# Sixty-four-row matmul pairs in a global attention: half-job projections, one-addition evictions, rotary products on GpSimd, and a planner that places the sums

## The diff under test

- The value matmuls and the jobs V, K, Q and W of the attention are done in pairs of 64-row matmuls. A value tile is two such pairs (half 0, half 1), the second one behind a semaphore of the first. Jobs form a chain: eight pairs of matmuls, each of which has the upper 64 rows of the job that ends beside the lower 64 rows of the job that starts. The 64-row sums `s` and the transposes stay at 128 rows.
- A K or Q job leaves PSUM by one addition (the bias); the exchange reads the sum from SBUF. Both rotary products go to GpSimd, which also still adds and squares.
- The planner keeps an estimate of VectorE's and GpSimd's time and starts a job only where its bank and input are planned to be free; up to 8/3 matmul slots a step instead of an even spread. The moves of the sums and the reciprocals are placed one at a time in the steps where VectorE is planned to be free.
- V tiles are spread 3 to each of four pairs. Pair 7 comes last as a whole, with up to 4 slots a step.
- The statistics of a W tile are moved behind all evictions of the step.

```diff
-PAIR_JOBS = [("K", 0), ("K", 1), ("K", 2), ("s", 4), ("K", 3), ...
+STEP, REACH = 1.07, 0.6
+TURNED = 5.5
...
+    def free(self, job, now):
+        t = now * STEP + REACH
+        return (self.bank_free.get(self.bank(job), 0.0) <= t
+                and self.input_ready.get(job, 1e9 if job[0] == "s" else 0.0) <= t)
...
+    def early_work(self, now, paced):
+        t, out = now * STEP, []
+        while self.sums:
+            ready, cost, item = self.sums[0]
+            late = now >= item[3] + 9
+            if paced and not late and (ready > t + 0.3 or max(self.dve, t) + cost > t + STEP + 0.15):
+                break
+            self.sums.popleft()
+            out.append(item)
+            self.dve = max(self.dve, t) + cost
...
     def attention(self):
-        for p in range(NP - 2):
+        self.push("K", 0, 1, 0)
+        for p in range(NP - 1):
+            for c in range(4):
+                if c > 0:
+                    self.push("K", 0, p + 1, c)
+            for c in range(4):
+                self.push("Q", 0, p + 1, c)
+            for c in (4, 5, 6, 7, 0, 1, 2, 3):
+                self.push("s", 0, p + 1, c)
             if p < 4:
-                for t in range(4 * p + 4, min(4 * p + 8, NT)):
+                for t in range(4 + 3 * p, 7 + 3 * p):
                     self.push("V", 0, t, 1)
...
-            self.pairs([(p, j) for j in range(4)], 60, 3)
...
-        for p, j in ((7, 0), (7, 1), (7, 2), (6, 3), (7, 3)):
+            self.pairs([(p, j) for j in range(4)], 8 / 3)
+        for p, j in ((7, 0), (7, 1), (7, 2), (7, 3)):
...
-                self.step(3, qk=u)
+                self.step(4, qk=u)
...
 # GpSimd, K and Q jobs
+                        e.tensor_tensor(m.TA[r % 2], m.TA[r % 2], m.COS[:, cols], ALU.mult).then_inc(s.P_rb, 1)
+                        e.tensor_tensor(m.TB[r % 2], m.TB[r % 2], m.SIN[:, cols], ALU.mult).then_inc(s.P_rb, 1)
+                        e.wait_ge(s.P_rb, 2 * (r + 1))
                         e.tensor_tensor(dst, m.TA[r % 2], m.TB[r % 2], ALU.add).then_inc(s.P_kq, 1)
...
 # TensorE, values
-                for h in range(2):
-                    k = e.matmul(bank(4 + h), m.V[a][i][:, 64 * h:64 * h + 128], P[:, h * 512:(h + 1) * 512],
-                                 start=first, stop=final)
-                k.then_inc(s.T_av, 1)
+                r = 64 * (i % 2)
+                e.matmul(bank(4), m.V[a][i][r:r + 64, 0:128], P[r:r + 64, 0:512], start=first, stop=False)
+                r = 64 - r
+                e.matmul(bank(5), m.V[a][i][r:r + 64, 64:192], P[r:r + 64, 512:1024],
+                         start=first, stop=False).then_inc(s.T_half, 1)
...
+            if half == 1:
+                r = 64 * ((i + 1) % 2)
+                e.wait_ge(s.T_half, u + 1)
+                e.matmul(bank(4), m.V[a][i][r:r + 64, 0:128], P[r:r + 64, 0:512], start=False, stop=final)
+                r = 64 - r
+                e.matmul(bank(5), m.V[a][i][r:r + 64, 64:192], P[r:r + 64, 512:1024],
+                         start=False, stop=final).then_inc(s.T_av, 1)
...
 # TensorE, jobs
+        def tensor_halves(e, ending, starting, m0, m1):
+            if m0 == 0:
+                if ending is not None:
+                    e.wait_ge(s.T_first, plan.firsts[ending] + 1)
+                if starting is not None:
+                    tensor_ready(e, INDEX[starting])
+            for c in range(m0, m1):
+                if ending is not None:
+                    w, x = operands(ending, c)
+                    i = e.matmul(bank(plan.half_bank[ending]), w[64:128, :], x[64:128, :], start=False, stop=c == 7)
+                if starting is not None:
+                    w, x = operands(starting, c)
+                    j = e.matmul(bank(plan.half_bank[starting]), w[0:64, :], x[0:64, :], start=c == 0, stop=False)
...
 # VectorE, K and Q jobs
-                e.scalar_tensor_tensor(m.TA[r % 2], src, bqk[:, b0:b0 + 1], m.COS[:, cols], ALU.add, ALU.mult).then_inc(s.V_ra, 1)
-                e.stream_shuffle(m.TB[r % 2], src, SHUF_SWAP).then_inc(s.V_pj, 1)
+                e.tensor_scalar(m.TA[r % 2], src, bqk[:, b0:b0 + 1], None, ALU.add).then_inc(s.V_pj, 1)
                 e.wait_ge(s.V_pj, evicted[g][1])
-                e.scalar_tensor_tensor(m.TB[r % 2], m.TB[r % 2], bqk[:, b0 + 8:b0 + 9], m.SIN[:, cols],
-                                       ALU.add, ALU.mult).then_inc(s.V_rb, 1)
+                e.stream_shuffle(m.TB[r % 2], m.TA[r % 2], SHUF_SWAP).then_inc(s.V_ra, 1)
```

More of the change, by code:

```diff
@@ L200, in bank @@
             return 4 + self.turn
+        if self.half is not None:
+            return 13 - self.half_bank[self.half]
         return 13 - max(6, self.banks[-1]) if self.banks else 6
@@ L207, in push, with order, choose @@
         self.queue.append((ready, (kind, l, a, b)))
+        self.order()
+    def order(self):
         self.queue.sort(key=lambda j: 0 if j[1][0] in "hX" else 1 if j[1][0] == "o" else 2)
+    def free(self, job, now):
+        t = now * STEP + REACH
+        return (self.bank_free.get(self.bank(job), 0.0) <= t
+                and self.input_ready.get(job, 1e9 if job[0] == "s" else 0.0) <= t)
+    def choose(self, now, paced):
+        heads = [i for i, (ready, job) in enumerate(self.queue) if ready <= now
+                 and (job[0] not in "kq" or job[2] == 0 or 15 in self.normed)
+                 and (job[0] != "W" or job[2] < 4 or self.normed.get(job[2] - 4, now) + 4 <= now)]
+        held = self.hold.get(self.half, 0) > now
+        if not paced:
+            if self.half is not None:
+                return ("two", None)
+            return ("one", heads[0]) if heads else None
+        for kinds in ("sX",) if held else ("sX", "KQ", "VW"):
+            i = next((i for i in heads if self.queue[i][1][0] in kinds), None)
+            if i is not None and self.free(self.queue[i][1], now):
+                return ("one" if kinds == "sX" else "two", i)
+        if self.half is not None and not held and not any(job[0] in "KQVW" and ready <= now + 3 for ready, job in self.queue):
+            return ("two", None)
+        return None
@@ new lines, in early_work @@
+    def early_work(self, now, paced):
[8 more added lines that the diff above has]
+            self.dve = max(self.dve, t) + cost
+            if item[0] == "R" and item[2] == 3:
+                self.pool = max(self.pool, self.dve) + 2.6
+                for h in range(2):
+                    self.later[now + 1 + h].append(("OT", item[1], h))
+        return out
@@ new lines, in late_work @@
+    def late_work(self, s, now):
+        t = now * STEP + STEP
+        for u in s.av:
+            n = self.units[u][0]
+            if self.units[u][3] and self.chunks[n][0] == "g":
+                self.dve = max(self.dve, t) + 1.25
+                self.sums.extend((self.dve, 0.7, ("S", n, k, now)) for k in range(2))
+                self.sums.extend((self.dve, 0.92, ("R", n, k, now)) for k in range(4))
+        for g in s.done:
+            kind = self.jobs[g][0]
+            if kind in "KQ" and len(self.added) > 1:
+                self.dve = max(self.dve, self.added[-2])
+            self.dve = max(self.dve, t) + {"K": 1.4, "Q": 1.4, "V": 1.05, "X": 1.3}.get(kind, 0.68)
+            self.bank_free[self.banks[g]] = self.dve - (0.75 if kind in "KQ" else 0) + 0.2
+            if kind in "KQ":
+                _, _, p, c = self.jobs[g]
+                self.pool = max(self.pool, self.dve) + TURNED
+                self.added.append(self.pool - 1.0)
+                self.input_ready[("s", 0, p, c + (4 if kind == "K" else 0))] = self.pool + 0.2
+        self.dve += sum(0.7 for g in s.done if self.jobs[g][0] == "W")
+        self.dve += sum(1.5 for e in s.ex if e[0] == "G0")
@@ L213, in step @@
         s.tr, s.qk, s.mlp, s.w2, s.nk = tr, qk, mlp, w2, nk
+        paced = qk is not None and self.chunks[self.units[qk][0]][0] == "g"
+        s.early = self.early_work(now, paced)
         while mm > 0:
             if self.open is None:
-                i = next((i for i, (ready, _) in enumerate(self.queue) if ready <= now), None)
-                if i is None or (len(s.done) > 1 and not self.wide):
+                what = self.choose(now, paced)
+                if what is None or (len(s.done) > 1 and not self.wide):
@@ L219, in step @@
                     break
[L220 to L229, removed]
@@ L230, in step @@
-            s.segs.append((g, m0, m1))
-            mm -= 2 if self.jobs[g][0] in "hX" else m1 - m0
+                job = None if what[1] is None else self.queue.pop(what[1])[1]
+                if what[0] == "two":
+                    if job is not None:
+                        self.half_bank[job] = self.bank(job)
+                    self.open = ["two", self.half, job, 0, 8]
+                else:
+                    self.open = ["one", len(self.jobs), None, 0, MM[job[0]]]
+                    self.banks.append(self.bank(job))
+                    self.jobs.append(job)
@@ L232, in step @@
```

(59 more changed lines are left out.)

122 lines of the change are left out of this document (84 added, 38 removed).

## The program it belongs to

```python
q = split_heads(x @ wq_w + wq_b)          # 16 heads x 2048 x 64
k = split_heads(x @ wk_w + wk_b)
v = split_heads(x @ wv_w + wv_b)
q, k = rope(q), rope(k)                   # x1*cos - x2*sin, x1*sin + x2*cos
attn = softmax(einsum('bhqd,bhkd->bhqk', q, k) * 64**-0.5)
y = einsum('bhqk,bhkd->bhqd', attn, v)
x = layernorm(x + y @ wo_w + wo_b)
x = layernorm(x + two_windowed_blocks(x)) # not touched
```

## Where the time went without the edit

| what | us |
|---|---|
| kernel before, median of 2 | 2288.52 |
| the profiled execution, own time | 2287.21 |
| its span, slowest core (cores 2264.0 to 2285.7) | 2285.7 |
| TensorE matmul busy | 2064.7 (90%) |
| VectorE busy | 1140.3 (50%) |
| ScalarE busy | 1124.4 (49%) |
| GpSimd busy | 677.9 (30%) |
| chain that ended last: TensorE / VectorE / ScalarE | 71% / 10% / 5% |
| L1522, exponential of the first attention | 512 times, 551.6 busy, 95.9 idle before |

### One profiled run, no edit

The page is one execution under the profiler, slowest core; times in us unless marked ns, Lnnn a source line. Parts: engine busy times, 40 slices in busy tenths (PEclk is TensorE's granted clock), DMA queues, the critical chain, the costliest instruction groups (busy, mean ns, idle before and its releaser), DMA issues.

```text
span 2285.7 us, 33603 instructions; the slowest of 8 cores (2264.0 to 2285.7 us)
## 1 busy us (share of the span) xinstructions
PE 2064.7 (90%) x10320; PEld 844.3 (37%) x10320; DVE 1140.3 (50%) x1759; ACT 1124.4 (49%) x1340; POOL 677.9 (30%) x558
## 2 busy tenths in 40 slices
PE   5999999999989778787999999997888899999998
PEld 2322222222223333333444444443333344444443
DVE  4565566556647857776422221115677642222454
ACT  2488889888877247675311221225767532121100
POOL 3243244333434564420110002226432011000443
PEclk9999999999999999999999999999999999999999
DMA  8200011300103350244652214423023456221343
GB/s 227 38 8 4 10 24 24 65 10 1 38 29 111 103 157 28 98 103 146 124 103 38 37 19 120 138 93 102 29 97 97 148 120 111 37 38 19 120 166 129
DMA packets 51929, 177.68 MB, mean 78 GB/s; under 512 B 6704, under 2 KB 7088, under 8 KB 49584
## 3 DMA queue, kind: packets, MB, share of 16 engines
q1 hardware_dynamic: 36640, 124.15, 16.0%
q0 software_dynamic: 15120, 51.39, 13.3%
HBM read 184.95 MB, written 41.95 MB: 99 GB/s over the span
## 4 chain that ended last, share of the span: by engine, by line
PE 71%; DVE 10%; issue 6%; ACT 5%; DMA 4%; POOL 2%; SPq 1%; DVEq 0%; ACTq 0%; POOLq 0%
PE PS L1242 23%; PE PS L1257 13%; PE PS L1119 9%; PE PS L1056 6%; PE PS L1162 5%; PE PS L1154 2%; PE PS L1203 2%; PE PS L1175 2%; DMA spill_x<-ARENA 2%; PE PS L1199 2%; PE PS L1209 1%; PE PS L1131 1%; ACT ARENA L1522 1%; DVE ARENA L1431 1%; DVE ARENA L1430 1%
## 5 line engine op out<-in xcount | busy, mean ns | idle before, releaser
L1522 ACT ACTIVATE ARENA<-PS,gbias 128x1024 bf16<-128x1024 f32 x512 | 551.6, 1114 | 95.9 <-PE PS L1057 94.3
L1242 PE MATMUL PS<-ARENA 128*128 128x512 bf16 x2688 | 585.5, 381 | 3.1 <-DVE ARENA L1350 3.1
L1242 PEld LDWEIGHTS PS<-ARENA 128*128 128x128 bf16 x2688 | 263.5, 98 | 320.7 <-issue 7.9
L1595 ACT ACTIVATE ARENA<-PS,b_s 128x512 f32<-128x512 f32 x168 | 115.2, 687 | 465.2 <-PE PS L1242 465.2
L1350 DVE SCALAR_TENSOR_TENSOR ARENA<-PS,b_s,ARENA 128x512 bf16<-128x512 f32 x168 | 125.9, 751 | 426.6 <-ACT ARENA L1595 426.4
L1119 PE MATMUL PS<-ARENA 128*128 128x512 bf16 x1024 | 306.9, 387 | 8.6 <-ACT ARENA L1522 7.4
L1257 PE MATMUL PS<-ARENA 128*128 128x512 bf16 x1408 | 308.2, 380 | 4.4 <-DVE ARENA L1344 4.4
L1056 PE MATMUL PS<-ARENA 64*128 64x512 bf16 x512 | 200.1, 391 | 13.0 <-ACT ARENA L1522 11.7
L1057 PE MATMUL PS<-ARENA 64*128 64x512 bf16 x512 | 200.8, 392 | 0.0
L1257 PEld LDWEIGHTS PS<-ARENA 128*128 128x128 bf16 x1408 | 137.4, 98 | 168.9 <-issue 7.5
L1533 ACT ACTIVATE ARENA<-PS,lbias 128x1024 bf16<-128x1024 f32 x144 | 154.8, 1085 | 52.2 <-PE PS L1074 52.0
(11 more groups left out here) (125 smaller groups left out, 2581.5 us busy)
## 6 DMA issues: line engine op xcount, KB each, us to landing
ARENA<-spill_x SPq DMA_DIRECT2D x80, 512.0 KB, 4.0
spill_x<-ARENA SPq DMA_DIRECT2D x64, 512.0 KB, 2.7
ARENA<-l_w POOLq DMA_DIRECT2D x44, 512.0 KB, 5.3
ARENA<-x SPq DMA_DIRECT2D x32, 512.0 KB, 5.9
ARENA<-l_w POOLq DMA_DIRECT2D x44, 256.0 KB, 8.4
ARENA<-xpos SPq DMA_DIRECT2D x8, 1024.0 KB, 6.8
ARENA<-spill_x SPq DMA_DIRECT2D x32, 256.0 KB, 3.1
out<-ARENA SPq DMA_DIRECT2D x16, 512.0 KB, 2.7
```

The costliest lines, as they stand in the source:

```text
L1242: k = e.matmul(bank(2 * p + ag), m.W1[cc % 4][:, c * 256 + ag * 128:c * 256 + ag * 128 + 128], m.XW[b][:, c, :], start=c == 0, stop=c == 7)
L1522: e.activation(exps(u), bank(2 * (u % 2), 2), AF.Exp, bias=gbias[a % 2][:, b:b + 1], scale=GSCALE).then_inc(s.S_exp, 1)
L1595: e.activation(m.GL[i % 3], bank(2 * mlp_pair(i)[0] + 1), AF.Gelu, bias=b1c[:, NHC + cc:NHC + cc + 1]).then_inc(s.S_gel, 1)
```

## Forecast, written ahead of the run

TensorE was taken to bound the first attention, ScalarE after the change in pairs 0 to 6. Waits of 92.6 - 20 - 15 give 57 us gained, less about 3 in the load stage: 2234 us, range 2206 to 2268.

## On the chip

Change in run time: +0.38%.

The changed kernel takes 2299.44 us (median of 15 runs, 2288.8 to 2570.7) where the kernel before took 2288.03 us beside it (14 runs). Executions in which one die ran at a lower clock are left out of the ratio, which is 1.0038 with a 95% interval of 1.0025 to 1.0050: about 9 us slower. The profiled execution took 2295.94 us, its span is 2294.4 us. (The sums `s` named among the changes are single 128-row matmuls in both kernels.)

A forecast was written before the change was run, and what follows sets the result against it.

The forecast's parts named there:

- In the attention TensorE sets the step, and two changes of row count cost 0.1 us each: First attention: TensorE, not ScalarE, sets the 1.08 us step; each 64/128-row change costs about 0.1 us more, twice a step.
- ScalarE then becomes the bound of pairs 0 to 6 at 1.08 us an exponential; 57 us are gained: Attention, pairs 0 to 6: TensorE needs 0.9 to 1.0 us a step, below the 1.08 us exponential; 57 us gained.
- The term for bursts and chunk ends: Attention: some 15 us of ScalarE's waits remain at chunk ends and bursts; two score buffers absorb part of the bursts.
- The load stage loses about 3 us: Load stage: may lose about 3 us, as a K or Q job holds GpSimd for four operations of up to 1.3 us.
- What ScalarE gains in the attention, the kernel gains: Attention to whole kernel: the 57 us of ScalarE waits removed was counted as kernel time gained, without a separate argument.
- GpSimd fits into a pair: Attention: GpSimd then needs roughly 50 of 70 us a pair, which still fits.
- The strongest way to the slower side was GpSimd's chain, with 2300 us: GpSimd's longer chain delays squares, sums and next operands; in-order TensorE waits; about 2300 us. Chance of any slower outcome 0.07.
- The 0.12 us a step: Attention: loss a step that, with a few us a pair, would use up the gain if GpSimd's chain delays TensorE.

## Review

### Why the prediction was wrong

The main cause of the outcome: the attention became 52.5 us shorter from first to last exponential (666.4 to 613.9 us), and nearly none of it reached the end, because what ends this stage is not its scores but the chain of output projection, norm, store, reload and transposes behind them. That chain takes 148 us before and 158 us after, from the first projection eviction to the last norm. It starts when pair 7's first chunk closes: its first eviction comes 14.1 us after the next chunk's first exponential before, and 16.5 us after it in the changed kernel. The change put the last chunk of pair 6 in front of it. This order, put into the kernel before with three rules of the plan that belong to it, costs 23 us (1.0101 [1.0070, 1.0133]), with scores that end 18 us sooner than before. The opposite was measured, too: with the planner's holds on projection and transposes taken out of the changed kernel the scores ended 42 us later, and the kernel took only 9 us more. Added to the order is a start of the scores that is 14 us later. Against both stand about 28 us: with the same order, the time from the first exponential to the first projection eviction is 594.9 us without the rest of the change and 566.8 us with it.

23 + 14 - 28 is 9 us, which is what was measured. That it closes so well is luck, as the first term is known only as 16 to 30 us. Nor is all of the 28 us faster steps: 22.5 are in pairs 0 to 5 and 7.8 in pair 6, where the chunk before pair 7 waited for pair 7's sums (27.5 us with the order in the kernel before, 17.4 in the changed kernel), and 2 are lost again before the first eviction. The 23 us were measured between two kernels that both have this wait (30.2 us for that chunk before), so what the order costs in a kernel without it is not known.

- *In the attention TensorE sets the step, and two changes of row count cost 0.1 us each.* Right in kind. Matmul pairs follow at 0.21 to 0.22 us in the changed kernel, and with values of 128 rows the 0.32 us gaps return. They are worth little, though: 0.2 us a step would be 77 us over the 384 steps of pairs 0 to 5, and those pairs took 9 us more, as a step without a job (0.86 us) still fits under an exponential. The Trainium skill, page "TensorEngine Tiling (Array Packing)", section "Tiling Modes", says that changing the tiling mode drains TensorE; the 0.32 us against 0.22 us of these traces agree.
- *ScalarE then becomes the bound of pairs 0 to 6 at 1.08 us an exponential; 57 us are gained.* ScalarE did not become the bound. The sum was one of ScalarE's waits before the exponentials, with 35 us left (20 beside the projection, 15 at chunk ends and bursts). Of 95.9 us before, 71.6 were left, 49.6 of them in pairs 0 to 5 (63.4 before), so 24 us went and not 57. That the attention became 52.5 us shorter, near 57, is luck. From first to last exponential 26 of the 52.5 us are less waiting, 12 are exponentials that overlap more (551.6 us busy before, 539.8 after), and 15 are ScalarE's small operations for pair 7's bound and for the norms, with the waits before them. The term for bursts and chunk ends was too small: exponentials can start 1.0 us apart, yet 64 of them take 75 to 77 us, 1.19 us each. Jobs come in bursts of three slots, in which a step takes 1.3 us, and each chunk's end costs one step of 1.8 to 2.5 us and one of 1.0 to 1.9 us (pairs 1 to 5). Two score buffers did not smooth that. Pairs 0 to 5 gained 22.7 us; the other 29.8 us are in pairs 6 and 7. There the order with its rules gives 14 us alone, and fewer projection jobs stand between the scores (8 are evicted before the last exponential starts, 13 with the order in the kernel before, 18 before). Those jobs are work moved, not saved.
- *The load stage loses about 3 us.* This term was mis-sized: 14 us. GpSimd runs four operations a job of 1.04 to 1.27 us in a row, TensorE's sums wait 9.6 us for its squares, and it works in order. With pair 0's products on VectorE the first exponential starts at 87.9 us instead of 104.0, and the kernel is 9 us faster.
- *What ScalarE gains in the attention, the kernel gains.* The prediction took this for granted, and it is the step that failed: of 52.5 us less attention the kernel kept nothing and became 9 us slower. It never asked what the lead would meet behind the last scores, nor what moving a chunk does to the first projection tile.
- *GpSimd fits into a pair.* Right for pairs 0 to 5: 51 of 80 us busy, and from 260 to 500 us TensorE waits for it nowhere, where it waited 8.1 us before. It failed at the ends. In the load stage nothing else covers it. In the windowed block it stands 18.1 us before a table that is fetched only behind the store of the last norm tile, with casts of norm tiles behind it, and TensorE stands 15.2 us; the order in the kernel before has the same wait, 14.1 us. Scaling that table two chunks later makes the kernel 8 us faster.
- *The strongest way to the slower side was GpSimd's chain, with 2300 us.* The time came out there, 2299.44 us, by luck: only the load stage is of this kind. The 0.12 us a step that it wanted are not in the traces, where a pair of heads takes 75 to 77 us in pairs 0 to 6 and took 78 to 88 before.

With the two repairs together (products of pair 0 on VectorE, the table scaled later) the kernel takes 2275.4 and 2277.0 us, 0.995 of before. Planning the projection more greedily is no repair: with its jobs no longer held for a planned free bank the kernel was at 1.0079, as TensorE then stood before the scores.

What stays open: an order that starts the projection early with the change's other parts was not reached. The one try, with the last chunk of pair 6 back between those of pair 7, had pair 7 not ready and lost 14 us there. How the 22.7 us of pairs 0 to 5 split among the planner, the 64-row jobs and the shorter evictions was not measured, beyond the 9 us of the values.

### What to carry to other kernels

Before counting a gain in a stage, find the first instruction of whatever ends the next stage and ask when that one starts; here four milestones of the kernel before (first score 90.0, first projection eviction 673.1, last score 756.4, last norm 821.0 us) show that the chain behind starts 83 us before the scores end. Work put on an idle engine is cheap only where the engines that read it have other work in their order: the same four GpSimd operations made TensorE wait nowhere from 260 to 500 us and cost 14 us at the start. A change of order that another part makes necessary is to be priced alone, as its cost can be the whole of the gain.

### What the runs showed of the hardware

- Two pairs of 64-row matmuls, each pair in opposite row halves and on two banks, can stand in for two 128-row matmuls at no cost in time: 0.21 to 0.22 us a pair, where 128-row matmuls start 0.20 to 0.23 us apart, at 1.16 times the matmul instructions of the whole kernel (11968 for 10320).
- GpSimd's product of 128x512 f32 takes 1.26 us where VectorE's fused addition and product took 0.75 us. The Trainium skill, "GPSIMD Engine Reference", section "Elementwise — side-by-side cycle accounting", gives a ratio of 1.96 for an addition of 2048 columns; the ratio here, with a shorter tile and another VectorE form, is 1.7.
- After TensorE's 15.2 us of idle time in the windowed block its granted clock is 0.50, the level of 1.2 GHz (845 to 855 us; the 0.60 and 0.61 below are means of stretches with some time at full clock in them), and the eight matmuls of 512 columns from 853.00 us on come 0.43 us apart, where those from 856.26 us on come 0.21 us apart. The busy time by stretch (granted clock is the figure behind POOL's) and the timeline:

```profile
836.00:851.00 15.00, 0.32 (x4) 0.11 (x2) 4.30 (x6) 0.69 (x1) 11.16 (x9) 0.60 0.43 165
853.00:857.00 4.00, 4.00 (x12) 1.52 (x13) 0.71 (x3) 2.19 (x5) 3.69 (x3) 0.61 0.97 166
```

```profile
836.03 0.28 PE L1183 MATMUL PS<-tri_s,ident_s 128*128 128x128 bf16 x2
851.50 1.01 PE L1360 MATMUL PS<-ident_s,ARENA 128*128 128x128 bf16 x8 [15.18 <-DVE ARENA L1596]
853.00 3.42 PE L1373 MATMUL PS<-ARENA 128*128 128x512 bf16 x8 [0.49 <-DVE ARENA L1596]
856.26 0.38 PE L1204 MATMUL PS<-ARENA,ones_s 128*128 128x512 bf16 x1
```

The stall thus costs more than its length. The Trainium skill, "TensorE: Matmul & The Clock Gate", section "Wait — 56ns, not 53.3ns?", gives 426.7 ns between matmuls of 512 columns at 1.2 GHz and 215.7 ns at 2.4 GHz; both agree with these rows.
